# Edge stage of a graph layer: sums of six pairs kept in two PSUM halves, block offsets loaded in groups, low parts moved from GpSimd to VectorE, a factor from VectorE to ScalarE

### What does this kernel compute?

```python
q = x_norm @ Wq.T + bq; k = x_norm @ Wk.T + bk; v = x_norm @ Wv.T + bv
dk = silu(edge_attr @ Wdk.T + bdk)          # [E, 256], from 64 columns an edge
dv = silu(edge_attr @ Wdv.T + bdv)
q_i = q[dst]; k_j = k[src]; v_j = v[src]
attn = sum(q_i * k_j * dk, axis=1)
attn = silu(attn) * cosine_cutoff(edge_weight)
msg = v_j * dv * attn[:, None]
agg = segment_sum(msg, dst, num_segments=N)
out = agg @ Wo.T + bo
```

### What does the change do?

- The sums of the six pairs of a half step stay in PSUM. A matmul with zeros clears all 512 columns of `agg_ps` at its start, and each pair's matmuls accumulate into the half (256 columns) that the parity of its block names. VectorE adds both halves to `agg` once a half step (two adds for six pairs, where it was six).
- Every block gets at least five pairs in the table, so that six pairs in a row meet two blocks at most.
- The table holds block offsets times 256. TensorE loads them in two groups a half step, not one in each pair; SyncE loads the six tile numbers in one group; VectorE loads one offset a half step.
- The low part of the edge attributes (`ea_lo`, once in two pairs) is made on VectorE, three pairs ahead of the products, and no longer on GpSimd.
- The factor is made on ScalarE by two activations of one column, no longer by one VectorE instruction on two columns. ScalarE's order in a step changes: the attention part (of pair p-4, where it was p-3) comes first, then the large Silu of p-2, then the rounding or the one-hots.

```diff
@@ table of items
-                    c(dve.tensor_scalar(of_block[:, 0:1], pairs_i[:, :], 2.0, None, ALU.mult))
+                    c(dve.tensor_scalar(of_block[:, 0:1], pairs_i[:, :], float(PAIRS - 1), 2.0, ALU.max, ALU.mult))
...
-                    c(dve.tensor_copy(tab_all[:, :, 1], blk_all[:, :]))
+                    c(dve.tensor_scalar(tab_all[:, :, 1], blk_all[:, :], float(D), None, ALU.mult))
@@ GpSimd
-                def rest_of_edges(half, g):
-                    group_done(pool, ea_rounded, half, g)
-                    pool.sem_inc(gate_pool, 1)
-                    two = slice(2 * g, 2 * g + 2)
-                    pool.tensor_tensor(ea_lo[:, two, :], ea_in[:, two, :], ea_hi[:, two, :].bitcast(F32),
-                                       ALU.subtract).then_inc(ea_split[g], 1)
@@ ScalarE
                         act.activation(gated[:, p % 3, :], logit[:, p % 3, :], ACT.Silu).then_inc(logit_silu[p % 3], 1)
+                        done(act, logit_silu, at)
+                        act.sem_inc(gate_act, 1)
+                        done(act, onehot_made, before(h, half, p, 3))
+                        act.sem_inc(gate_act, 1)
+                        for k in range(2):
+                            ins = act.activation(factor[:, p % 3, k:k + 1], gated[:, p % 3, k:k + 1], ACT.Copy,
+                                                 scale=meta_in[:, h, 1, 2 * p + k:2 * p + k + 1])
+                        ins.then_inc(factor_made[p % 3], 1)
 
                 def half_step(h, half):
                     for p in range(PAIRS):
+                        attention(before(h, half, p, 4))
+                        silu(before(h, half, p, 2))
                         if p % 2 == 0:
                             round_edges(half, p // 2)
                         else:
                             one_hots_t(half, p // 2)
-                        silu(before(h, half, p, 2))
-                        attention(before(h, half, p, 3))
@@ TensorE
-                        b = pe.value_load(blocks_in[0:1, h, 2 * p:2 * p + 1], min_val=0, max_val=NT - 1)
...
-                        done(pe, added, before(h, half, p, 1))
+                        if p == 0:
+                            slot_free(pe, added, half, 2)
+                            pe.matmul(agg_ps[:, :], zeros_r[:, :], w_hi[:, :], start=True, stop=False)
                         done(pe, onehot_made, at)
                         done(pe, kv_made, at)
+                        pe.sem_inc(gate_pe, 1)
+                        slot = block_at[p] & D
                         for k in range(2):
-                            mm = pe.matmul(agg_ps[:, 0:D], onehot[:, p % 3, k, :], kv_in[:, 2 * p + k, D:2 * D],
-                                           start=(k == 0), stop=(k == 1))
+                            mm = pe.matmul(agg_ps[:, ds(slot, D)], onehot[:, p % 3, k, :],
+                                           kv_in[:, 2 * p + k, D:2 * D], start=False,
+                                           stop=(p == PAIRS - 1 and k == 1))
                         mm.then_inc(sum_made[p % 3], 1)
 
                 def half_step(h, half):
+                    old = offsets(before(h, half, 0, 1), PAIRS - SUM_LAG, PAIRS)
                     for p in range(PAIRS):
                         products(h, half, p)
+                        if p == Q_LAG:
+                            new = offsets((h, half, 0), 0, PAIRS - Q_LAG)
+                        q_rows(before(h, half, p, Q_LAG), old if p < Q_LAG else new)
+                        sums(before(h, half, p, SUM_LAG), old if p < SUM_LAG else new)
@@ VectorE
-                        dve.tensor_tensor(factor[:, p % 3, :], gated[:, p % 3, :], meta_in[:, h, 1, 2 * p:2 * p + 2],
-                                          ALU.mult).then_inc(factor_made[p % 3], 1)
+                def rest_of_edges(half, g):
+                    group_done(dve, ea_rounded, half, g)
+                    two = slice(2 * g, 2 * g + 2)
+                    dve.tensor_tensor(ea_lo[:, two, :], ea_in[:, two, :], ea_hi[:, two, :].bitcast(F32),
+                                      ALU.subtract).then_inc(ea_split[g], 1)
...
-                        dve.tensor_tensor(agg[:, ds(b * D, D)], agg[:, ds(b * D, D)], agg_ps[:, 0:D],
-                                          ALU.add).then_inc(added[p % 3], 1)
+                        even = b + (b & D)
+                        odd = b + (D - (b & D))
+                        for slot, at_block in enumerate((even, odd)):
+                            rows = agg_all[:, ds(at_block, D)]
+                            dve.tensor_tensor(rows, rows, agg_ps[:, slot * D:(slot + 1) * D],
+                                              ALU.add).then_inc(added, 1)
```

More of the change, by code:

```diff
@@ L56 @@
 SUM_LAG = 3
-MAX_CH = -(-(2 * -(-ET // 2) * NT) // CH)
+MAX_CH = -(-(2 * max(-(-ET // 2), PAIRS - 1) * NT) // CH)
 MAX_ITEMS = MAX_CH * CH
@@ L154, in named, with many @@
             return in_use[-1]
+        def many(eng, row, top):
+            _, values = nc.values_load_multi_w_load_instructions(
+                row, engines=[eng.engine], min_val=0, max_val=top,
+                skip_runtime_bounds_check_because="the item table is made from clamped numbers")
+            return values
         def next_phase():
@@ L182, in build_program @@
         q_room = ExitStack()
-        agg = ctx.enter_context(nc.sbuf_tensor("agg", [P, NT * D], F32))[:, :]
+        agg_all = ctx.enter_context(nc.sbuf_tensor("agg", [P, (NT + 1) * D], F32))[:, :]
+        agg = agg_all[:, 0:NT * D]
         with ExitStack() as first_room:
@@ L279, in build_program @@
             tab_i = sb("tab_i", [P, 1], I32)
-            tab_f = sb("tab_f", [P, 2])
+            tab_f = sb("tab_f", [P, 3])
             tab_row = sb("tab_row", [2, P], I32)
-            tile_col, blk_col = tab_f[:, 0:1], tab_f[:, 1:2]
+            tile_col, blk_at, blk_col = (tab_f[:, k:k + 1] for k in range(3))
             src_g = sb("src_g", [P, P], I32)
@@ L669, in evacuate @@
                                       ALU.add).then_inc(evacuated[s], 1)
-                LINKS = 21
+                LINKS = 22
                 c = Chain(dve, s_link)
-                c.n = CH_IN * LINKS - 98
+                c.n = CH_IN * LINKS - 99
                 dve.sem_inc(s_link, c.n)
@@ L695, in find_tiles @@
                     link(dve.tensor_scalar(tile_col[:, :], tile_col[:, :], 0.0, None, ALU.max))
+                    link(dve.tensor_scalar(blk_at, blk_col, float(D), None, ALU.mult))
                     link(dve.tensor_copy(tab_i[:, :], tile_col[:, :]))
@@ L835, in turn_row @@
                 def turn_row():
-                    pe.matmul(meta_ps[0:2, 3 * P:3 * P + CH], tab_f[0:CH, :], ident[0:CH, 0:CH], start=True,
+                    pe.matmul(meta_ps[0:2, 3 * P:3 * P + CH], tab_f[0:CH, 0:2], ident[0:CH, 0:CH], start=True,
                               stop=True).then_inc(rows_turned, 1)
@@ L882, in build_program @@
             ones_r = sb("ones_r", [P, P], F32R)
+            zeros_r = sb("zeros_r", [P, P], F32R)
             ea_in = sb("ea_in", [P, PAIRS, P])
@@ L936, in build_program @@
             sum_made = each("sum_made")
-            added = each("added")
+            added = sem("added")
             block = s3.enter_context(nc.Block())
@@ L991, in half_step @@
                     sp.sem_inc(gate_sp, 1)
+                    tiles = many(sp, tiles_in[0:1, h, 0:U:2], ET - 1)
                     for p in range(PAIRS):
@@ L997, in half_step @@
                                          .unsqueeze(0).to_broadcast([P, 4 * P])).then_inc(rel_landed[p // 2], 16)
-                        t = sp.value_load(tiles_in[0:1, h, 2 * p:2 * p + 1], min_val=0, max_val=ET - 1)
                         group_done(sp, ea_split, half - 1, p // 2)
@@ L1002, in half_step @@
                             sp.dma_start(ea_in[k * R:(k + 1) * R, p, :],
-                                         a["edge_attr_t"][ds(t + k, 1), k * R:(k + 1) * R, :]
+                                         a["edge_attr_t"][ds(tiles[p] + k, 1), k * R:(k + 1) * R, :]
                                          .rearrange("a r e -> (a r) e")).then_inc(ea_landed[p], 16)
-                    done(sp, added, (h, half - 2, PAIRS - 1))
+                    if not isinstance(half, int):
+                        sp.wait_ge(added, 2 * half - 2)
                     with nc.allow_non_contiguous_dma(reason="twelve numbers"):
@@ L1037, in half_step @@
                                 .then_inc(kv_landed[u], 16)
-                        if p % 2 == 0:
-                            rest_of_edges(half, p // 2)
                 half_steps(pool, half_step)
@@ L1082, in attention @@
                         act.sem_inc(gate_act, 1)
+                        if p == 0:
+                            act.wait_ge(meta_landed[h], landed(h, half))
+                            act.sem_inc(gate_act, 1)
```

(95 more changed lines are left out.)

### What did one profiled run look like?

How to read it: one execution, slowest core, us unless ns; L and a number is a source line. 1 busy time by engine, 2 the same in 40 slices (tenths; PEclk the granted TensorE clock), 3 DMA queues, 4 the chain that set the end, 5 groups by cost and what they waited for, 6 DMA issues and landing times. The chain is left out here.

```text
span 2396.8 us, 60934 instructions
## 1 busy us (share of the span) xinstructions
PE 2141.8 (89%) x13637; PEld 1680.2 (70%) x13638; DVE 1892.4 (79%) x5589; ACT 1384.8 (58%) x2593; POOL 1447.6 (60%) x1488
## 2 busy tenths in 40 slices
PE   3785799999999999999999999676199999999998
PEld 1674466666666666666666666575199999999998
DVE  7566799999999999999999999576256656656654
ACT  0344567677777777677776776266154444444443
POOL 0454677877878778787787877256624435434422
PEclk6898799999999999999999999787599999999999
DMA  4554677877777777778787877453332233233222
GB/s 131 105 159 115 193 224 224 234 229 228 232 225 232 231 227 233 225 233 230 227 233 222 233 229 209 162 188 130 130 65 73 43 79 73 41 80 78 38 43 44
DMA packets 282771, 391.30 MB, mean 163 GB/s; under 512 B 74487, under 2 KB 212231, under 8 KB 282593
## 3 DMA queue, kind: packets, MB, share of 16 engines
q0 software_dynamic: 93216, 267.31, 39.8%
q1 hardware_dynamic: 182448, 117.02, 17.6%
q10 hardware_dynamic: 7056, 6.43, 1.0%
HBM read 333.89 MB, written 57.74 MB: 163 GB/s over the span
## 5 line engine op out<-in xcount | busy, mean ns | idle before, releaser
L1035 POOL DMA_INDIRECT kv_in<-kv_table,src_i x864 | 822.3, 952 | 269.5 <-issue 232.3
L1176 DVE TENSOR_TENSOR kv_in<-kv_in,dkv 128x1024 f32<-128x1024 f32 x432 | 525.9, 1217 | 11.2 <-ACT dkv L1076 10.6
L1140 PE MATMUL agg_ps<-kv_in,onehot 128*128 128x256 f32 x1728 | 478.1, 400 | 11.0 <-DVE agg L1217 7.4
L1076 ACT ACTIVATE dkv<-dkv 128x1024 f32<-128x1024 f32 x432 | 435.1, 1007 | 81.0 <-PE dkv L1114 75.9
L1837 POOL DMA_INDIRECT out_x<-weighed,row_i x106 | 164.5, 1552 | 404.1 <-DVEq L2019 373.9
L1140 PEld LDWEIGHTS agg_ps<-kv_in,onehot 128*128 128x128 f32 x1728 | 294.2, 190 | 85.2 <-issue 42.0
L1945 ACT ACTIVATE h_ps<-h_ps,b_cols 128x256 f32<-128x256 f32 x424 | 171.3, 446 | 302.5 <-PE h_ps L1897 302.5
L1204 DVE CUSTOM_DVE_ANT_0 kv_in<-kv_in,q_ps 128x256 f32<-128x256 f32 x864 | 325.3, 413 | 7.4 <-PE q_ps L1130 7.4
L1129 PEld LDWEIGHTS q_ps<-q_hi,onehot_t 128*128 128x128 f32 x864 | 162.7, 188 | 170.3 <-issue 170.3
L1129 PE MATMUL q_ps<-q_hi,onehot_t 128*128 x864 | 269.1, 334 | 11.2 <-issue 5.3
L1194 DVE TENSOR_SCALAR onehot<-iota_free,meta_in,factor 128x128 f32<-128x128 f32 x864 | 266.8, 375 | 0.2
(11 more groups left out here) (310 smaller groups left out, 4635.4 us busy)
## 6 DMA issues: line engine op xcount, KB each, us to landing
rel_in<-rel_rows SPq DMA_DIRECT2D x216, 128.0 KB
ea_in<-in_edge_attr_t SPq DMA_DIRECT2D x864, 32.0 KB
xs<-slot_x SPq DMA_DIRECT2D x55, 272.0 KB
kv_in<-kv_table,src_i POOLq DMA_INDIRECT x864
kv_table<-kv_out SPq DMA_DIRECT2D x49, 256.0 KB
w_raw<-in_w POOLq DMA_DIRECT2D x12, 1024.0 KB
agg<-in_x SPq DMA_DIRECT2D x7, 896.0 KB, 10.4
res_table<-agg ACTq DMA_DIRECT2D x49, 128.0 KB
```

What stands on the lines that cost most here:

```text
L1035: pool.indirect_dma_start(kv_in[:, u, :], None, kv_table, bass.IndirectOffsetOnAxis(ap=src_i[:, h, u:u + 1], axis=0)) \
L1076: act.activation(dkv[:, p % 3, :, :], dkv[:, p % 3, :, :], ACT.Silu).then_inc(dkv_silu[p % 3], 1)
L1140: mm = pe.matmul(agg_ps[:, 0:D], onehot[:, p % 3, k, :], kv_in[:, 2 * p + k, D:2 * D], start=(k == 0), stop=(k == 1))
L1176: dve.tensor_tensor(kv, kv, dkv[:, p % 3, :, :], ALU.mult).then_inc(kv_made[p % 3], 1)
```

### How long did it take before?

| quantity | value |
|---|---|
| time, median of 3 runs (lowest to highest) | 2398.53 us (2397.05 to 2404.7) |
| profiled execution: its own time, its span | 2398.59 us, 2396.8 us |
| pairs worked in the stretch 700 to 1300 us | 209 (2.87 us each) |
| busy in the stretch 900 to 1100 us: PE, DVE, ACT, POOL | 198.49, 198.18, 142.52, 159.32 us of 200 |
| granted TensorE clock there, share of the DMA engines | 1.00, 0.79 |

### What was predicted before the run?

Prediction: TensorE bounds the edge stage at 2.73 us a pair, less a little for grouped loads, plus 0.04 for clearing; with some coupling 2.765, 0.105 less, times 432 pairs = 45 us saved, giving 2353 us, range 2326 to 2392.

### Did it help?

About level: a run takes 0.48% more time than it did.

The changed kernel took 2409.25 us (median of 5 runs, 2406.9 to 2412.51), beside 2398.53 us before (5 runs, 2396.39 to 2404.7): ratio 1.0048, 95% interval 1.0031 to 1.0066. The profiled execution took 2412.37 us, its span is 2410.6 us. The kernel is slower by half a per cent; the forecast was 2353 us, faster by 1.9%.

What follows compares the result with a forecast made beforehand.

Steps and rivals of the forecast that it cites:

- 0.04 us a pair for clearing in every sixth pair: On TensorE in the edge stage: the clearing in every sixth pair adds 0.04 us to the 2.73 us a pair.
- forecast gain of 45: Edge stage: 2.765 us a pair, 0.105 less than before, times 432 pairs gives 45 us.
- TensorE sets the end, at 2.73 us less a little for the grouped loads: Edge stage: TensorE's shortest cycle without a gap, 2.73 us a pair, less a little for grouped loads, bounds the changed kernel.
- Three engines full before, GpSimd without rest: Edge stage before: three engines full at 2.87 us a pair; GpSimd's work and idle make 601.6 of 600 us.
- The low parts are the step on the path: Edge stage: taking low parts off GpSimd saves it 0.37 us a pair; adds and factor mostly make room for them.
- The strongest way to slower: Edge stage: ScalarE's logit-to-factor chain holds VectorE's one-hots, register work delays sums; 0.05 us more a pair gives 2420 us; slower 0.09.
- register work on TensorE ahead of each sum: Edge stage, part of the way to slower: register work on TensorE delays each sum; no size of its own.
- Stretching of VectorE beside GpSimd: Edge stage: VectorE's one-hots took 1.26 while GpSimd made a low part, otherwise 0.60; the change removes that.

### Why was the prediction wrong?

**Main cause of the measured outcome.** With one PSUM accumulator for six pairs, TensorE can't clear it before VectorE has added both halves, and VectorE has those adds behind its other work. Once in six pairs TensorE therefore stands about 1.1 us in front of the matmul with zeros that clears it (its q matmuls follow each other by 0.12 us, and the clearing starts 1.23 us after the last; the trace, which models the ends, has an idle time of 0.95 us), then clears for 0.33 us, and passes the delay on to the q rows that VectorE needs. The period of six pairs became 17.52 us where 6 x 2.665 would be 16.0. One edit shows it: with the clearing and the first sum issued one product group later, all work the same, the kernel took 2348.76 us, ratio 0.9808 to before, against 1.0048 for the change as made.

**The step that failed** is the term "0.04 us a pair for clearing in every sixth pair". It priced the clearing matmul (0.33 us; as a term 0.055) and not the wait before it. The diff said what it waits for: the adds of the half step before. Before the change the same dependency was there for every pair and just fitted: from the issue of a sum to the end of its add it took 2.65 us, and a step of TensorE 2.73. The batch took five of six such dependencies away. At the sixth TensorE has the same room, one step of 2.67 us, but the way took 3.73 us: there are two adds (0.33 us more), and VectorE came to the product ahead of them 0.88 us later after the sum than before, 0.35 of it a low part, less 0.13 for the factor that is gone (read from one half step of each trace). From one product group to the next it is then 4.22 us in place of 2.665, and (4.22 - 2.665) / 6 = 0.26 us a pair in place of 0.04 is 0.22 x 432 = 95 us, more than the whole forecast gain of 45; the shorter cycle, 2.665 for 2.73, gave 0.065 x 432 = 28 us of it back. Put into the forecast's 2.73 + 0.04 this makes 2.925 us a pair; 2.92 was measured.

**TensorE sets the end, at 2.73 us less a little for the grouped loads: right.** It is 2.665 from pair to pair in the changed kernel. With the stop taken away (clearing and first sum one product group later) the stage ran 216 to 217 pairs in 600 us, 2.77 us a pair, where 2.765 was forecast, and the time was 2348.76 us where 2353 was forecast. The sum of the engines' work was sound; what it left out was an order between two of them.

**Three engines full before, GpSimd without rest: nearly right, on a sum that doesn't show it.** The prediction added busy time and idle time of GpSimd's queue to 601.6 of 600 us, but these two always fill the stretch: in the changed kernel the gathers alone give 389.7 + 211.7 = 601.4 us, with rests of 2 us among them. What shows it is the time from start to start where the queue doesn't wait: 0.95 us for a gather and 0.30 to the next, and for four gathers and a low part 5.65 us in the kernel before (gathers at 1002.80 and 1008.45 us), 2.83 us a pair where 2.87 were run. With the low parts alone put back on GpSimd the kernel ran at 2.85, which is this limit (2.855 there). With low parts and factor put back and only the sums batched it took 2393.36 us, no change from before, at 2.88 us a pair with GpSimd needing 2.84, VectorE busy 194 us of 200 and TensorE's stop still there. With an add after every pair and the rest of the change kept, VectorE was full and it took 2423.0 us.

**"The low parts are the step on the path": not shown for the kernel before, wrong for the changed one.** On GpSimd they keep a pair at 2.83 us or more, and without them and without the stop a pair took 2.77; that they alone held the kernel before was not tried. Once the stop exists, VectorE's work between two stops lengthens the loop, and the low parts are such work. With the low parts alone put back on GpSimd the kernel took 2381.97 us, about 25 us less than the change by the ratios.

**The strongest way to slower named ScalarE's chain: a real part, not the main one.** The two one-column activations have a mean of 287 ns and not the 204 of the two-column one, and 0.21 us of waiting precedes them; VectorE's one-hots waited 29.6 us in 600 for the factor. With the factor alone put back on VectorE it took 2383.94 us. But with TensorE's order mended and the factor left on ScalarE the wait was still 18.9 us in 600, and that kernel was the fastest of all. Whether the factor would be better on VectorE in that kernel was not tried. The other half of the forecast's way to slower, register work on TensorE ahead of each sum, did not come: TensorE's idle time before the sums is 0.0 us in 600, where it was 4.2.

**Stretching of VectorE beside GpSimd: right, and small in the kernel before.** One-hots of two tiles take 1.22 us beside a low part on GpSimd and 0.60 otherwise; with the low parts on VectorE the longest single one is 515 ns, where it was 743. But their mean over 600 us fell only from 376 to 352 ns, 0.05 us a pair (with the low parts alone put back it was 435). The Trainium skill's page "SBUF — State Buffer", in its section on the two separate sides, has a port pair that GpSimd and VectorE, in a two-port mode or with two inputs in SBUF, take in turn and hold for a whole instruction; the stretched one-hots beside low parts agree with it.

**What the first trace of the change should have been read for.** TensorE fell from 198 to 189 us busy of 200, in gaps of the same length, one in six pairs. The Trainium skill's page "Perfetto Trace Analysis", section on the optimization strategy, says that the same gap, repeated on the engine that should be full, can mean too few buffers for the next tile; here it was a single accumulator, and work put in the gap served instead of a second one.

### What carries over to other kernels?

When work is batched to save instructions, write down the chain that hands the one buffer back (last write, reader's queue, release, first write of the next batch) and ask what the first engine has to do in that time: a sum of busy times doesn't contain it. If there is no second buffer, delay the first write by a piece of independent work. And judge moves between engines only with such a stop taken away: with it, each move back looked like a gain of about 25 us, although both together gave 13, and the fastest version has both moves.

### What did the runs show beside this?

Putting the two adds ahead of the product shortened a wait of TensorE and gave VectorE one of its own: 0.58 us before the adds in each half step, 19.9 us in 600, "issue" in the trace. The register load and address work stand there, and in the changed kernel, where a product of 1.13 us ran before the adds, no idle time stood before them; that this work is the 0.58 us is inferred. Small ScalarE activations were dearer than their width suggests: two of one column each, the second behind the first, 0.48 us together, beside 0.20 for the one of two columns (a Silu, where the others are copies with a scale).
